# Second attention: the tokens' own part of the scores on GpSimd and ScalarE in place of TensorE

## The diff under test

The own part is no longer a TensorE product. GpSimd multiplies each tile of `z_c` with a row `w1` that is spread over all partitions (128 more columns in the `small` input), between its `xb` additions; ScalarE copies each product with a running sum (`accum_out`), two tiles at a time, at four places of its program; VectorE's `take_own` waits for these sums and adds the bias. The clock-keeping products of the first step go from two to three, and project(0) no longer waits for `cb_ready`.

```diff
@@ -61,7 +61,8 @@
 C_BSIM = 11
 C_WR = 12
 C_BQV = C_WR + NE
-N_SMALL = C_BQV + P
+C_OWN = C_BQV + P
+N_SMALL = C_OWN + P
 
 K_ID, K_ONES, K_EXP = 0, P, 2 * P
 K_MAGIC, K_NMAGIC = (K_EXP + NT * NE + k for k in range(2))
@@ -188,6 +189,7 @@
 
         lqT = z["f"]
         cb = sb("cb", [P, NT])
+        own, own_sum = sb("own", [P, NT, P]), sb("own_sum", [P, NT])
         hqT, xb, ehT = tqc, tq, x0
         tgb = sb("tgb", [P, P])
         mrow = sb("mrow", [P, NT])
@@ -293,11 +295,12 @@
             sem(n) for n in ("tq_ready", "scales_ready", "qT_psum", "qT_ready"))
         gu_ready, sil_ready, h_ready, th_ready, hq_ready, down_ready, x2_ready = (
             sem(n) for n in ("gu_ready", "sil_ready", "h_ready", "th_ready", "hq_ready", "down_ready", "x2_ready"))
-        lqT_ready, c_psum, cb_ready, hqT_ready, ehT_ready, xb_ready = (
-            sem(n) for n in ("lqT_ready", "c_psum", "cb_ready", "hqT_ready", "ehT_ready", "xb_ready"))
+        lqT_ready, own_sums, cb_ready, hqT_ready, ehT_ready, xb_ready = (
+            sem(n) for n in ("lqT_ready", "own_sums", "cb_ready", "hqT_ready", "ehT_ready", "xb_ready"))
         mbest_ready, mT_psum, nM_ready, nMB_psum, pm_ready, pw_ready, hb_psum, weff_ready = (
             sem(n) for n in ("mbest_ready", "mT_psum", "nM_ready", "nMB_psum", "pm_ready", "pw_ready", "hb_psum",
                              "weff_ready"))
+        own_ready = sem("own_ready")
         proj_ready, x3_ready, logits_psum, ls_ready, ex_ready, mask_ready, rank_psum = (
             sem(n) for n in ("proj_ready", "x3_ready", "logits_psum", "ls_ready", "ex_ready", "mask_ready",
                              "rank_psum"))
@@ -325,7 +328,6 @@
         ROWS_A, KEYS_A = bank[6], bank[7]
         ENC_BANK = (5, 4, 5, 5)
         SMALL, PROJ = bank[6], bank[7]
-        OWN = (SMALL, SMALL, PROJ, PROJ)
 
         TH_DVE, TH_ACT, TH_POOL = (1,), (0, 3, 4), (2, 5)
         HQ_ORDER = (1, 0, 2, 3, 4, 5)
@@ -496,7 +498,13 @@
 
             pool.wait_ge(gates_ready, 1)
             link(pool.tensor_scalar(tgb[:, :], sm[:, C_BQV:C_BQV + P], tg[:, 1:2], 0.0, ALU.mult, ALU.add))
-            for i in range(NT):
+            for i in range(NT + TPB):
+                if i >= TPB:
+                    pool.wait_ge(z_ready["c"], i - TPB + 1)
+                    pool.tensor_tensor(own[:, i - TPB, :], z["c"][:, i - TPB, :], sm[:, C_OWN:C_OWN + P], ALU.mult)\
+                        .then_inc(own_ready, 1)
+                if i >= NT:
+                    continue
                 pool.wait_ge(x2_ready, i // TPB + 1)
                 pool.tensor_tensor(xb[:, i, :], x2[:, i, :], tgb[:, :], ALU.add).then_inc(xb_ready, 1)
 
@@ -702,8 +710,17 @@
                 act.activation(lqT[:, b * TPB:(b + 1) * TPB, :], zT["c"][:, b * TPB:(b + 1) * TPB, :], ACT.Identity,
                                bias=sm[:, C_W2:C_W2 + 1], scale=sm[:, C_W3:C_W3 + 1]).then_inc(lqT_ready, 1)
 
+            def sum_own(b):
+
+                for i in range(b * TPB, (b + 1) * TPB):
+                    act.wait_ge(own_ready, i + 1)
+                    act.activation(own[:, i, :], own[:, i, :], ACT.Copy, accum_out=own_sum[:, i:i + 1])\
+                        .then_inc(own_sums, 1)
+
             for b in range(2):
                 guess_c(b)
+            for b in range(2):
+                sum_own(b)
             guess_c(2)
             softmax_exp("c", 0)
             softmax_exp("c", 1)
@@ -714,9 +731,12 @@
                 if i + 2 < NT:
                     softmax_exp("c", i + 2)
                 if i == 0:
+                    sum_own(2)
                     guess_c(3)
                 if i in (1, 2):
                     take_lqT(i + 1)
+                if i == 2:
+                    sum_own(3)
                 if i < NT and t == 0:
 
                     act.wait_ge(pm_ready, b + 1)
@@ -970,15 +990,6 @@
                 transposes(lambda t: bank[ENC_BANK[b]][:, t * P:(t + 1) * P], lambda t: z["c"][:, b * TPB + t, :], TPB)\
                     .then_inc(zT_psum["c"], 1)
 
-            def own_part(b):
-
-                pe.wait_ge(zT_ready["c"], b + 1)
-                pe.wait_ge(x2_ready, NB if b >= 2 else 2)
-                for i in range(b * TPB, (b + 1) * TPB):
-                    ins = pe.matmul(OWN[b][:, S_C + i:S_C + i + 1], zT["c"][:, i, :], sm[:, C_W1:C_W1 + 1],
-                                    start=True, stop=True)
-                ins.then_inc(c_psum, 1)
-
             def turn_rows_n(b):
                 pe.wait_ge(x3_ready, b + 1)
                 if b == 0:
@@ -996,7 +1007,6 @@
                     pe.wait_ge(x3_ready, b)
                 else:
                     pe.wait_ge(x2_ready, NB)
-                    pe.wait_ge(cb_ready, NB - 1)
                 pe.wait_ge(weff_ready, b + 1)
                 for t in range(TPB):
                     pe.matmul(PROJ[:, (TPB + t) * P:(TPB + t + 1) * P], zT["c"][:, b * TPB + t, :],
@@ -1034,9 +1044,8 @@
                     for n in range(TPB):
                         pe.wait_ge(lqT_ready, 1)
                         scores("c", n, lqT, keysT)
-                    own_part(0)
-                    own_part(1)
-                    keep_clock(2, 4)
+                    pe.wait_ge(zT_ready["c"], 2)
+                    keep_clock(3, 4)
                 if i < NT:
                     turn_probs("c", i)
                 if i + 2 < NT:
@@ -1050,8 +1059,6 @@
                     if b:
                         pe.wait_ge(weff_ready, b)
                     pe.transpose(SMALL[0:1, S_ROW:S_ROW + P], mbest[:, b:b + 1], ident).then_inc(mT_psum, 1)
-                if i in (1, 2):
-                    own_part(i + 1)
                 if t == 0 and 1 <= b < NB + 1:
                     project(b - 1)
                 if i == 0:
@@ -1506,9 +1513,9 @@
 
             def take_own(b, n):
 
-                dve.wait_ge(c_psum, b + n)
                 sl = slice(b * TPB, (b + n) * TPB)
-                dve.tensor_scalar(cb[:, sl], OWN[b][:, sl], sm[:, C_BSIM:C_BSIM + 1], None, ALU.add)\
+                dve.wait_ge(own_sums, (b + n) * TPB)
+                dve.tensor_scalar(cb[:, sl], own_sum[:, sl], sm[:, C_BSIM:C_BSIM + 1], None, ALU.add)\
                     .then_inc(cb_ready, 1)
 
             def best_scores(b):
@@ -1842,7 +1849,8 @@
     small = np.concatenate([
         a["L1_xattn_w_sim"].reshape(3, P).T, a["L1_ffn_ln_gamma"].reshape(P, 1), a["L1_ffn_ln_beta"].reshape(P, 1),
         column(a["g_xattn"]), column(a["g_ffn"]), column(a["L0_ffn_clip_x"]), column(a["L0_ffn_clip_down"]),
-        column(a["L1_xattn_b_sim"]), a["L1_ffn_Wr"].T, column(a["L1_xattn_b_qv"])], axis=1)
+        column(a["L1_xattn_b_sim"]), a["L1_ffn_Wr"].T, column(a["L1_xattn_b_qv"]),
+        column(a["L1_xattn_w_sim"].reshape(3, P)[0])], axis=1)
     c32, c16 = constants()
     arrays = {
         "x": a["x"],
```

## The program it belongs to

```python
def _L1_xattn_ref(encoder_hc, decoder_hq, w_sim, b_sim, W_qv, b_qv):   # encoder_hc = layernorm(x)
    w1, w2, w3 = (w_sim[:d], w_sim[d:2 * d], w_sim[2 * d:])
    Sim = (encoder_hc @ w1)[:, :, None] + (decoder_hq @ w2)[:, None, :] \
        + jnp.einsum('bid,bjd->bij', encoder_hc * w3, decoder_hq) + b_sim[0]
    A = jax.nn.softmax(Sim, axis=2)
    hq_hat = jnp.einsum('bij,bjd->bid', A, decoder_hq)
    Batt = jax.nn.softmax(jnp.max(Sim, axis=2), axis=1)
    hc_bar = jnp.einsum('bi,bid->bd', Batt, encoder_hc)[:, None, :]
    hc_hat = jnp.broadcast_to(hc_bar, encoder_hc.shape)
    feats = jnp.concatenate([encoder_hc, hq_hat, encoder_hc * hq_hat, encoder_hc * hc_hat], axis=-1)
    return feats @ W_qv + b_qv
```

## Where the time went without the edit

| what | value |
| --- | --- |
| time, three runs | 188.25 us (187.24 to 189.79) |
| profiled execution: its time, its span | 187.05 us, 185.2 us |
| busy: PE, DVE, ACT, POOL | 82%, 72%, 48%, 46% of the span |
| chain that ended last, by engine | PE 60%, DVE 26%, issue 6%, ACT 5% |
| mean granted TensorE clock | 0.965 of full speed |
| second attention in the trace | about 62 to 97 us |
| own-part products L978, 64 to 98 us | 16 records, 2.0 us busy, in three places: 67.44, 74.35, 79.16 us |
| variance guess, L604 then L605 (ACT) | 0.29 us, then 0.20 us |
| `pw`, L723 (ACT), 128x2 | 0.20 us, and 0.19 us for the accumulator's read |

### Profiler output for the unedited kernel

How to read it: one execution, slowest core, us unless ns; L and a number is a source line. 1 busy time by engine, 2 the same in 40 slices (tenths; PEclk the granted TensorE clock), 3 DMA queues, 4 the chain that set the end, 5 groups by cost and what they waited for, 6 DMA issues and landing times.

```text
span 185.2 us, 2969 instructions
## 1 busy us (share of the span) xinstructions
PE 151.8 (82%) x899; PEld 120.3 (65%) x899; DVE 133.9 (72%) x475; ACT 88.7 (48%) x229; POOL 84.7 (46%) x109
## 2 busy tenths in 40 slices
PE   0578699746357788989999888989999999999980
PEld 0325477622055556767888766789988797898870
DVE  3766876577978998728668999868487877664354
ACT  4324566365723224653663522325566866785220
POOL 2171672604924311101344241068848888867811
PEclk9999999996859999999999999999999999999997
DMA  4999990000330000000012210012343662134844
GB/s 107 304 262 339 375 350 10 2 0 0 113 113 0 7 0 0 0 0 26 6 57 58 60 28 0 0 25 50 41 107 58 159 142 33 14 32 36 140 115 113
DMA packets 17166, 15.19 MB, mean 82 GB/s; under 512 B 1948, under 2 KB 14768, under 8 KB 17024
## 3 DMA queue, kind: packets, MB, share of 16 engines
q1 hardware_dynamic: 14208, 13.31, 23.2%
q0 software_dynamic: 2944, 1.71, 7.9%
HBM read 12.03 MB, written 3.24 MB: 82 GB/s over the span
## 4 chain that ended last, share of the span: by engine, by line
PE 60%; DVE 26%; issue 6%; ACT 5%; DMA 1%; DVEq 0%; SPq 0%; ACTq 0%
PE bank L867 6%; PE bank L1221 6%; PE bank L1186 5%; PE bank L838 5%; PE bank L1192 4%; PE bank L1187 4%; PE bank L1137 4%; PE bank L891 3%; PE bank L1080 3%; PE bank L1198 3%; PE bank L844 3%; DVE h L1453 2%; PE bank L1213 2%; DVE nmax_a L1358 1%; PE bank L1118 1%
## 5 line engine op out<-in xcount | busy, mean ns | idle before, releaser
L570 POOL DMA_INDIRECT both_rows<-x,idx_s x14 | 22.4, 1601 | 4.7 <-issue 4.0
L1797 DVE TENSOR_TENSOR room<-bank,probsT 128x320 f32<-128x320 f32 x32 | 15.5, 490 | 12.2 <-ACT probsT L806 12.0
L1186 PE MATMUL bank<-xhl,whl 128*128 128x320 f32 x64 | 21.9, 351 | 1.0 <-ACT xhl L765 0.7
L806 ACT ACTIVATE probsT<-bank 128x320 f32<-128x320 f32 x32 | 13.9, 437 | 16.9 <-PE bank L1192 16.9
L1187 PE MATMUL bank<-xhl,whl 128*128 128x320 f32 x64 | 19.2, 308 | 0.0
L549 POOL DMA_INDIRECT keys<-z_rows,idx_g x11 | 11.2, 1022 | 12.5 <-DVE ws L1712 9.5
L844 PE MATMUL bank<-c 128*128 128x256 f32 x56 | 15.0, 415 | 0.0
L1192 PE MATMUL bank<-xhl,whl 128*128 128x320 f32 x64 | 14.4, 309 | 0.0
L1186 PEld LDWEIGHTS bank<-xhl,whl 128*128 128x128 f32 x64 | 12.0, 188 | 2.7 <-ACT xhl L765 1.0
L1187 PEld LDWEIGHTS bank<-xhl,whl 128*128 128x128 f32 x64 | 12.1, 189 | 0.4
L844 PEld LDWEIGHTS bank<-c 128*128 128x128 f32 x56 | 11.1, 208 | 1.5
(11 more groups left out here) (281 smaller groups left out, 391.5 us busy)
## 6 DMA issues: line engine op xcount, KB each, us to landing
w<-w_T SPq DMA_DIRECT2D x8, 512.0 KB, 3.9
w<-w_T SPq DMA_DIRECT2D x8, 256.0 KB, 8.6
keysT<-ctx_T SPq DMA_DIRECT2D x1, 1024.0 KB, 7.6
keys<-ctx_keys SPq DMA_DIRECT2D x1, 768.0 KB, 7.1
both_rows<-zero SPq DMA_DIRECT2D x8, 64.0 KB, 6.5
both_rows<-x_wt SPq DMA_DIRECT2D x4, 128.0 KB, 1.8
z_rows<-z_a SPq DMA_DIRECT2D x4, 128.0 KB, 2.0
tqc<-both_rows SPq DMA_DIRECT2D x1, 512.0 KB, 4.6
```

The lines of the kernel that those rows point to most:

```text
L570: pool.indirect_dma_start(both_rows, bass.IndirectOffsetOnAxis(ap=idx, axis=0), rows, None, bounds_check=2 * TOK - 1, oob_is_err=False, co ...
L806: act.activation(silu[:, n % 2, :], bank[2 * (n % 2)][:, 0:CAP], ACT.Silu).then_inc(silu_e, 1)
L1186: pe.matmul(dst, whl[:, e % 2, 0, cols], xhl[:, e % 2, 0, :], start=True, stop=False)
L1797: dve.tensor_tensor(he[:, e % 2, c, :], bank[2 * (n % 2) + 1][:, 0:CAP], silu[:, n % 2, :], ALU.mult)\
```

## On the chip

Run time went up by 1.1%.

The changed kernel takes 1.0114 of the time before (95% interval 1.0075 to 1.0153): about 2.1 us more (1.14% of 187 to 188 us), a difference clear of noise and within 2%. The median of its first five executions is 189.75 us against 188.25 us, 1.5 us more; in the two later series the kernel before had medians of 187.15 us (11 executions) and 187.06 us (13), against which the rise is larger.

What follows compares the result with a forecast made beforehand. From 62 to 97 us no engine is full and short links between the five engines bound it. Queue delays reach +1.9 us in all, eating the early project(0): 188.25 + 1.8 = 190.0 us, range 188.0 to 191.9.

Steps and rivals of the forecast that it cites:

- First term: Second attention's start: GpSimd's product 3 waits behind tile 4's addition, delaying sum and variance guess; first exponential +0.5 us.
- Second term: At `pw`: product 5 behind tile 6's addition delays sum and guess; TensorE's L1069 starts 1.2 us late instead of 0.5.
- Third term: Behind project(0): late sums of tiles 6 and 7 delay `cb`, then `nM`; L1061 at 83.75 instead of 81.82.
- The other side of the forecast: Second attention: sums slip into idle ScalarE time and project(0)'s 1.1 us is kept: 187.2 us; no separate chance given.
- the far side: Over 2% slower, if the longer TensorE gaps cost granted clock; chance 0.15.

## Looking back

### Why the time rose by 1.1%, and what of the prediction held

The main cause is a wait. In the changed kernel VectorE takes `cb` (the own part plus the bias) of the last two tiles before it reduces `nM`, `cb` waits for ScalarE's sums, and TensorE stands empty for 1.66 us. With that one `cb` moved behind `nM` and `pm`, and all else of the change kept, the delay at the second `pm` fell from 1.88 us to 0.14 us and the time from 1.0114 (1.0075 to 1.0153) to 1.0054 (1.0005 to 1.0103) of before. So the trace shows the wait to decide nearly the whole delay of the stage; the times show about half of the loss gone, with overlapping intervals, and what holds the other half is not shown.

Counted by what each piece adds, the 1.88 us are 0.66 us by which GpSimd's products hold up VectorE (with them alone the kernel took 1.0047 of before), 0.72 us by which the sums delay ScalarE's variance guesses (with both, unread, it took 1.0091), and 0.50 us by which the wait outlasts that. Against these stood project(0), which starts 1.16 us earlier relative to its stage; the wait swallowed this gain as well, and 1.16 and 0.50 us together are the 1.66 us of empty TensorE.

- The forecast was 190.0 us, a little slower, from a sum of +1.9 us at TensorE's product behind the second `nM`; the trace shows +1.88 there, and the median was 189.75 us. The total held, the terms less so.
- First term, the guess behind a sum behind a product behind GpSimd's addition: forecast +0.5 us at the first exponential. The mechanism is right: with the products moved ahead of the additions (and the empty stretch filled) it vanished. The first exponential was 0.97 us late, of which the sums' part is 0.30 us, 0.44 us at the next row maximum.
- Second term, the same at `pw`: the forecast had 1.2 us there in all, of which 0.7 new. Measured are 1.38 us in all, 0.72 us of them from both sums together. The second hold-up was taken as 0.7 us and is 0.45; and 0.17 us of the first is absorbed on the way.
- Third term, `cb` ahead of `nM`: forecast +0.7 us on top, measured +0.50. The sums were taken as 0.4 us each; two of them take 0.67 us from the first's start to the end of the last read, and the first begins 0.1 us before the operation ahead of it ends.
- What was missing is the hold-up of VectorE. The prediction counted GpSimd's work as free where nothing reads it. Three VectorE operations of 0.15 to 0.16 us took 0.38 to 0.41 us each beside GpSimd operations, 0.70 us more together, and `zT_c`, which stands behind them on the chain, came 0.67 us late. All three terms on the list were too large, by 0.2 to 0.3 us each, and that hid the 0.67 us: the right total came from a wrong list, and that it was right is luck.
- The other side of the forecast was 187.2 us, if the sums slip into idle ScalarE time and project(0) keeps its 1.1 us. project(0) did come 1.16 us earlier, but even with the wait at `nM` gone the trace was not ahead of before but 0.14 us behind: the gain only paid for the hold-up and the two delayed guesses.
- That the change is over 2% slower if the longer TensorE gaps cost granted clock was given as the way to the far side, and it came true in part of the executions. Windows of the changed kernel (stretch, busy time of the engines, granted clock third from the right):

```profile
core 0: us, PE busy (x) PEld busy (x) DVE busy (x) ACT busy (x) POOL busy (x), PEclk, DMA share, GB/s
...
82.00:84.00 2.00, 0.37 (x4) 0.18 (x2) 0.41 (x2) 1.53 (x7) 0.00 (x0) 1.00 0.00 0
...
86.00:88.00 2.00, 2.00 (x8) 1.58 (x7) 1.27 (x6) 0.61 (x2) 0.00 (x0) 0.50 0.00 0
...
92.00:94.00 2.00, 2.00 (x15) 1.42 (x14) 0.88 (x2) 1.01 (x3) 0.55 (x1) 1.00 0.03 4
```

TensorE was busy for 0.37 us of the two microseconds to 84 us, and from 85 to 91 us the granted clock was 0.5, the level of 1.2 GHz instead of 2.4. Eight products that take 1.97 us at full clock took 3.76, and the distance to the kernel before grew from 2.21 us (1.88 and the 0.33 that this execution was late at 62.5 us) to 5.56 us, by 3.35. With three clock-keeping products put into the stretch and every wait left as it was, the clock stayed full from 82 us on and no execution of fourteen passed 190.2 us, against five of nine over 192.5 us. With the stretch closed by moving the last `cb` instead, the clock stayed full there too and none of four executions passed 189.5 us. All this fits that the empty stretch brings the fall; why some executions of the changed kernel escape it is not shown.

The hold-up of VectorE is what the Trainium skill describes under "SBUF — State Buffer", "SBUF: two separate sides": VectorE and GpSimd share one port pair, which is an exclusive lock for the whole instruction, so that a VectorE operation with two SBUF inputs and a GpSimd operation that reads SBUF wait for each other. The traces here agree: the three operations, which have two such inputs each, end 0.02 to 0.03 us after GpSimd's.

### What to carry to other kernels

Work moved to an idle engine is not free when its result, or merely its place in a queue, stands in front of a short serial chain: for each new operation ask what its engine does next, and for each consumer what its engine does next. Here one `cb` placed a few operations too early gave away the 1.2 us that the removed TensorE products had freed. And GpSimd work beside a chain of tiny VectorE operations can lengthen each of them until the GpSimd operation ends: here from 0.16 to about 0.4 us, three times in a row.

### What the runs showed of the hardware that was not expected

- A VectorE operation of 128x2 elements (0.16 us alone) started beside a GpSimd product or addition of 128x128 (0.44 to 0.49 us) ended 0.02 to 0.03 us after it: 0.38 to 0.41 us. The same happened to `cb`: 0.42 us beside GpSimd's products, 0.23 where GpSimd was idle. The row maxima, which read PSUM, kept their 0.66 to 0.69 us beside it.
- One stretch of 1.66 us without a TensorE product, behind a stage with several shorter ones, was followed by a fall of the granted clock to 0.5 for about 6 us in the two profiled executions of that kernel, which cost 3.35 us in the first; the longer times of five of nine executions fit that, though only two have a trace.
- Falls of this kind are not tied to one place: traces of other variants had one at 66 to 70 us (0.4 us lost) and one at 106 to 110 us (0.97 us lost). What decides between an execution with and one without was not found.
